# First attention of a four-block model: 32-row products in waves, two-bank maxima, products of zeros

### What is the reference?

```python
attn = jnp.einsum('bhnd,bhmd->bhnm', q, k) * scale
attn = jax.nn.softmax(attn, axis=-1)
out = jnp.einsum('bhnm,bhmd->bhnd', attn, v)
out = out.transpose(0, 2, 1, 3).reshape(B, N, C) @ Wo
x = x + gate_msa[:, None, :] * out
```

### What was edited?

Each product of the first attention now reads only its head's strip of 32 rows. One wave issues two scores and the two products for the maxima 13 pairs ahead; the four lie on four different strips and go to four banks. VectorE takes the maxima of two neighbouring banks in one instruction, with two pairs of banks (3 to 6). Scores, transposed maxima and all but the last spread sums take turns in banks 0 to 2, and the output moves to bank 7. After every second wave, with exceptions, two full-array bfloat16 products of zeros are issued, one after every pair of the lead-in. ScalarE copies the maxima row two exponentials later, and takes the logarithm of the sums one later. The second attention keeps its order.

```diff
+        slots = []
+        for h in range(NE // 2):
+            if h == 0:
+                slots.append(("turn", 0))
+            slots += [("score", 2 * h), ("score", 2 * h + 1)]
+            if h % 8 == 4 and h // 8 + 1 < NG:
+                slots.append(("turn", h // 8 + 1))
+            if h % 16 == 6 and h >= 16:
+                slots.append(("spread", h // 16 - 1))
+        slot_of = {use: n for n, use in enumerate(slots)}
...
+        def max_bank(p):
+            return BANKS + 2 * (p % 2)
...
+                    def take_slot(kind, n):
+                        at = slot_of[kind, n] - BANKS
+                        if at >= 0:
+                            last, m = slots[at]
+                            pe.wait_ge(s[{"score": "b_exp", "turn": "m_row", "spread": "o_log"}[last]], m + 1)
+                    def fill(begun):
+                        if begun:
+                            mm(ps[:, out_bank(v, 0), :], warm[:, 0:P], warm[:], start=False, stop=False)
+                        else:
+                            mm(ps[:, out_bank(v, 0), :], warm[:, 0:P], warm[:], start=True, stop=True)
+                    def wait_max_pair(p):
+                        if p % 8 == 0:
+                            i = p // 8
                             pe.wait_ge(s[f"stage{i % RING}"], (1 + HG) * 16 * (i // RING + 1))
-                        if n >= BANKS:
-                            pe.wait_ge(s["a_max"], n - BANKS + 1)
-                        mm(ps[:, BANKS + n % BANKS, :], qg[i % RING][:, qt * P:(qt + 1) * P], kg[i % RING][:, j, :],
-                           start=True, stop=True).then_inc(s["a_score"], 1)
+                        if p >= 2:
+                            pe.wait_ge(s["a_max"], p - 1)
+                    def max_product(p, u):
+                        i, qt, j = p // 8, p % 8 // 2, 2 * (p % 2) + u
+                        rows = slice(SP * j, SP * (j + 1))
+                        mm(ps[:, max_bank(p) + u, :], qg[i % RING][rows, qt * P:(qt + 1) * P],
+                           kg[i % RING][rows, j, :], start=True, stop=True).then_inc(s["a_score"], 1)
+                    def wave(h):
+                        i, kt, p = h // 8, h % 8 // 2, h + LAG // 2
+                        if h % 8 == 0:
+                            pe.wait_ge(s[f"mrow_in{i % 2}"], 32 * (i // 2 + 1))
+                        for e in (2 * h, 2 * h + 1):
+                            take_slot("score", e)
+                        if p < NE // 2:
+                            wait_max_pair(p)
+                        for u in range(2):
+                            e, j = 2 * h + u, 2 * (h % 2) + u
+                            rows = slice(SP * j, SP * (j + 1))
+                            mm(ps[:, score_bank(v, e), :], kg[i % RING][rows, j, kt * P:(kt + 1) * P], qg[i % RING][rows, :],
+                               start=True, stop=True).then_inc(s["b_raw"], 1)
+                        if p < NE // 2:
+                            for u in range(2):
+                                max_product(p, u)
...
                     if v != BOUNDED:
-                        for n in range(LAG):
-                            if n == 20:
+                        for p in range(LAG // 2):
+                            if p == 10:
                                 turn_max(0)
-                            a_block(n)
...
+                            wait_max_pair(p)
+                            for u in range(2):
+                                max_product(p, u)
+                            fill(False)
+                        for h in range(NE // 2 + 2):
+                            i = h // 8
+                            if h < NE // 2:
+                                wave(h)
+                            if h >= 3 and h % 2 == 1:
+                                values((h - 3) // 2)
+                            if h % 2 == 0 and h < NE // 2 and (h < 4 or (h - 4) // 2 % 8 != 7):
+                                for _ in range(2):
+                                    fill(h >= 4)
+                            if h % 8 == 4 and i + 1 < NG:
+                                turn_max(i + 1)
+                            if h % 16 == 6 and 2 <= i < NG:
+                                spread_sums(i // 2 - 1)
...
-                            if e % 16 == 8 and i + 1 < NG:
+                            if e % 16 == 10 and i + 1 < NG:
                                 m_row(i + 1)
-                            if e % 32 == 13 and i >= 2:
+                            if e % 32 == 14 and i >= 2:
                                 invert(i // 2 - 1)
```

VectorE's side for `v == 0`:

```diff
-                        dv.wait_ge(s["a_score"], n + 1)
-                        dst = mx[i % 2][:, c:c + 1]
-                        bank = ps[:, BANKS + n % BANKS, :]
+                        dv.wait_ge(s["a_score"], 2 * p + 2)
+                        dst = mx[i % 2][:, c:c + 2]
...
-                            V.tensor_reduce(dst, bank, AX.X, ALU.max).then_inc(s["a_max"], 1)
+                            V.tensor_reduce(dst, ps[:, max_bank(p):max_bank(p) + 2, :], AX.X, ALU.max).then_inc(s["a_max"], 1)
```

More of the change, by code:

```diff
@@ L223, in prob_of, with slot_bank, score_bank @@
             return prob[:, e % NPROB, :]
+        slots = []
[8 more added lines that the diff above has]
+        slot_of = {use: n for n, use in enumerate(slots)}
+        def slot_bank(kind, n):
+            return slot_of[kind, n] % BANKS
+        def score_bank(v, e):
+            return e % (2 * BANKS) if v == BOUNDED else slot_bank("score", e)
         def out_bank(v, r):
-            return 6 + r % 2 if v == BOUNDED else 6
+            return 6 + r % 2 if v == BOUNDED else 7
         def spread_bank(v, r):
-            return 6 + r % 2 if v == BOUNDED else 7
+            if v == BOUNDED:
+                return 6 + r % 2
+            return slot_bank("spread", r) if r < NR - 1 else 2 * BANKS
+        def max_bank(p):
+            return BANKS + 2 * (p % 2)
         def v_cols(i):
@@ L437, in softmax @@
                     ring = 2 * BANKS if v == BOUNDED else BANKS
-                    def a_block(n):
-                        i, qt, j = n // 16, n % 16 // 4, n % 4
-                        if n % 16 == 0:
-                            pe.wait_ge(s[f"stage{i % RING}"], (1 + HG) * 16 * (i // RING + 1))
-                        if n >= BANKS:
-                            pe.wait_ge(s["a_max"], n - BANKS + 1)
-                        mm(ps[:, BANKS + n % BANKS, :], qg[i % RING][:, qt * P:(qt + 1) * P], kg[i % RING][:, j, :],
-                           start=True, stop=True).then_inc(s["a_score"], 1)
+                    def take_slot(kind, n):
[3 more added lines that the diff above has]
+                            pe.wait_ge(s[{"score": "b_exp", "turn": "m_row", "spread": "o_log"}[last]], m + 1)
@@ L449, in turn_max @@
                     def turn_max(i):
                         pe.wait_ge(s["nm_lo"], i + 1)
[L452 to L455, removed]
+                        take_slot("turn", i)
                         for qt in range(TT):
-                            last = nc.tensor.transpose(ps[0:2 * HG, 7, qt * P:(qt + 1) * P],
+                            last = nc.tensor.transpose(ps[0:2 * HG, slot_bank("turn", i), qt * P:(qt + 1) * P],
@@ L465, in score @@
                         if e % 16 == 0:
[L466 to L469, removed]
+                            pe.wait_ge(s[f"stage{i % RING}"], (1 + HG) * 16 * (i // RING + 1))
                         if e >= ring:
                             pe.wait_ge(s["b_exp"], e - ring + 1)
-                        mm(ps[:, e % ring, :], kg[i % RING][:, j, kt * P:(kt + 1) * P], qg[i % RING][:],
+                        mm(ps[:, score_bank(v, e), :], kg[i % RING][:, j, kt * P:(kt + 1) * P], qg[i % RING][:],
                            start=True, stop=True).then_inc(s["b_raw"], 1)
@@ L511, in spread_sums @@
                         pe.wait_ge(s["o_copied"], r + 1)
-                        if r >= 1:
-                            pe.wait_ge(s["o_log"], r)
-                        pe.wait_ge(s["m_row"], min(2 * r + 4, NG))
+                        if r < NR - 1:
+                            take_slot("spread", r)
+                        else:
+                            pe.wait_ge(s["a_max"], NE // 2)
                         mm(ps[:, spread_bank(v, r), :], wt["sumwide"], osb[r % 2][:],
@@ new lines, in softmax @@
+                            wait_max_pair(p)
[15 more added lines that the diff above has]
+                                spread_sums(i // 2 - 1)
+                            if v == 0 and h == NE // 2 - 4:
+                                pe.wait_ge(s_bdiag, TT)
+                                mm(ps[:, BANKS, :], ones, diag[:], start=True, stop=True).then_inc(s_bspread, 1)
+                                pe.wait_ge(s_flag0, 3)
+                                mm(ps[:, BANKS + 1, 0:1], ones, over_all[:], start=True, stop=True).then_inc(s_over, 1)
+                    else:
```

(47 more changed lines are left out.)

### What does the profiler show before the change?

How to read it: one execution, slowest core, us unless ns; L and a number is a source line. 1 busy time by engine, 2 the same in 40 slices (tenths; PEclk the granted TensorE clock), 3 DMA queues, 4 the chain that set the end, 5 groups by cost and what they waited for, 6 DMA issues and landing times.

```text
span 353.9 us, 3984 instructions
## 1 busy us (share of the span) xinstructions
PE 318.6 (90%) x1390; PEld 151.0 (43%) x1390; DVE 229.2 (65%) x323; ACT 227.0 (64%) x353; POOL 24.1 (7%) x23
## 2 busy tenths in 40 slices
PE   8889989939999999999999989873999999997886
PEld 2656533424545545545533324341434444353332
DVE  2873231779987778878794120275899999995201
ACT  5358676330366777776797356387989898883280
POOL 9300330000000000000000000300000000000300
PEclk9899899975799999999999999997899999999999
DMA  7921900057302101101000000007752110000001
GB/s 285 404 98 22 334 2 0 17 164 246 110 2 61 61 5 59 62 4 60 2 4 1 0 0 2 0 22 211 252 163 66 44 52 26 2 0 2 0 1 65
DMA packets 11657, 25.75 MB, mean 73 GB/s; under 512 B 1968, under 2 KB 2096, under 8 KB 11120
## 3 DMA queue, kind: packets, MB, share of 16 engines
q1 hardware_dynamic: 11632, 25.43, 21.4%
HBM read 18.48 MB, written 8.91 MB: 77 GB/s over the span
## 4 chain that ended last, share of the span: by engine, by line
PE 52%; DVE 30%; ACT 9%; DMA 3%; issue 3%; SPq 2%; DVEq 0%; ACTq 0%
DVE prob L843 20%; PE ps L472 9%; PE ps L489 9%; PE ps L446 6%; PE ps L396 5%; PE ps L388 5%; PE ps L372 4%; PE ps L367 4%; DVE mx L777 3%; DMA kg<-split_k 2%; ACT lnv L1011 2%; PE ps L357 1%; ACT rstd L1013 1%; SPq L316 1%; PE ps L560 1%
## 5 line engine op out<-in xcount | busy, mean ns | idle before, releaser
L472 PE MATMUL ps<-qg,kg 128*128 128x512 f32 x256 | 95.4, 439 | 7.0 <-DVE vx L738 6.0
L777 DVE TENSOR_REDUCE mx<-ps 128x1 f32<-128x512 f32 x128 | 79.9, 684 | 17.4 <-PE ps L446 17.2
L1119 ACT ACTIVATE prob<-ps 128x512 f32<-128x512 f32 x128 | 67.3, 598 | 25.5 <-PE ps L472 25.1
L472 PEld LDWEIGHTS ps<-qg,kg 128*128 128x128 f32 x256 | 45.9, 193 | 67.9 <-ACT prob L1119 25.7
L843 DVE TENSOR_TENSOR prob<-prob,bias_k 128x2048 f32<-128x2048 f32 x32 | 70.9, 2279 | 3.6 <-ACT prob L1104 3.6
L489 PE MATMUL ps<-prob,vx 128*32 128x512 f32 x512 | 68.0, 604 | 2.4 <-DVE prob L843 1.0
L1104 ACT ACTIVATE prob<-ps 128x1024 f32<-128x1024 f32 x64 | 62.2, 1032 | 8.3 <-PE ps L472 5.6
L446 PE MATMUL ps<-kg,qg 128*128 128x512 f32 x128 | 55.9, 467 | 6.6 <-DMA kg<-split_k 6.2
L1208 POOL TENSOR_SCALAR state_b<-state,gate_b 128x512 f32<-128x512 f32 x10 | 15.6, 1566 | 309.0 <-DVE state L700 308.9
L446 PEld LDWEIGHTS ps<-kg,qg 128*128 128x128 f32 x128 | 26.4, 208 | 19.7 <-DVE mx L777 8.1
L388 PE MATMUL ps<-xm,weights 128*128 128x512 f32 x44 | 22.2, 640 | 5.7 <-DVE xm L688 3.8
(11 more groups left out here) (160 smaller groups left out, 285.6 us busy)
## 6 DMA issues: line engine op xcount, KB each, us to landing
qg<-split_q SPq DMA_DIRECT2D x16, 256.0 KB, 2.6
kg<-split_k SPq DMA_DIRECT2D x64, 64.0 KB, 2.3
weights<-weights_in SPq DMA_DIRECT2D x1, 2052.0 KB, 13.5
weights<-weights_in SPq DMA_DIRECT2D x1, 1536.0 KB, 8.8
bias_k<-bias_by_key SPq DMA_DIRECT2D x1, 1024.0 KB, 17.0
weights<-bias_by_query SPq DMA_DIRECT2D x1, 1024.0 KB, 4.9
split_q<-rows_q SPq DMA_DIRECT2D x2, 512.0 KB, 7.5
split_k<-rows_k SPq DMA_DIRECT2D x2, 512.0 KB, 8.5
```

Of the source, the lines that this page charges most:

```text
L472: mm(ps[:, e % ring, :], kg[i % RING][:, j, kt * P:(kt + 1) * P], qg[i % RING][:], start=True, stop=True).then_inc(s["b_raw"], 1)
L777: V.tensor_reduce(dst, bank, AX.X, ALU.max).then_inc(s["a_max"], 1)
L1119: A(prob_of(e), ps[:, e % ring, :], ACT.Exp).then_inc(s["b_exp"], 1)
```

### What were the times without the change?

| what | value |
|---|---|
| time, median of 3 runs | 357.36 us (355.23 to 358.65) |
| profiled execution: its own time, and its span | 355.69 us, 353.9 us |
| TensorE matmuls busy | 318.6 us (90%) |
| VectorE busy, ScalarE busy | 229.2 us (65%), 227.0 us (64%) |
| first attention's maxima, VectorE | 128 at 684 ns mean |
| first attention's exponentials, ScalarE | 128 at 598 ns mean |

### What did the forecast say?

TensorE was taken to pace the first attention, with the other engines the limit once strips overlap. Gains of 12 us with both kinds running and 3 in the tail, less one for waits, made 14: 343 us, range 335 to 354.

### Faster or slower?

Change in run time: -1.2%.

The changed kernel takes 352.75 us (median of 4 runs, 351.71 to 353.45) against 357.35: a ratio of 0.9883, interval 0.9836 to 0.993, or 4.6 us less. Its profiled execution took 353.45 us, with a span of 351.6.

The account below looks back on a forecast made before the run.

Parts of the forecast that it names:

- The overlap of the strips: First attention: four products on separate 32-row strips run together, cutting TensorE's part of a pair to about 1.1 us.
- the pace set on top of it: First attention, maxima and exponentials running together: 1.38 us a pair expected, against 1.61 before the change.
- waves that wait for both neighbours: First attention: counted with three score banks and a later maxima row in expecting 1.38 us a pair.
- the tail: Last 26 exponentials of the first attention, 177.3 to 195.8 us before the change: 3 us more gained.
- the half clock in the lead-in: Before the first exponentials: the stretch stays bound by VectorE, its clock at 0.50 for part of it.
- the part with both kinds: Maxima and exponentials together, 95.0 to 177.3 us before the change: 51 pairs times 0.23 gain 12 us.
- 1 for waits: One us counted as lost to waits, named beside the lead-in.
- The feared other side: Strips don't overlap, or the clock stays at 0.50: some 366 us; slower by over 1% had chance 0.12.
- The zeros were feared: If strips don't overlap or the clock stays at 0.50, products of zeros add about 0.2 us a pair.

### Why the forecast had the direction and the mechanism, and three times the gain

**The overlap of the strips was forecast and is the cause of the gain.** Before the change four products of 128 rows took TensorE 0.93 us, from 133.17 to 134.10 us of its trace:

```profile
133.17 0.40 PE L446 MATMUL ps<-kg,qg 128*128 128x512 f32 x1
...
134.10 0.39 PE L446 MATMUL ps<-kg,qg 128*128 128x512 f32 x1
```

A wave of four on four strips takes 0.43. With all else as changed and the products put back to 128 rows, the kernel took 369.03 us in place of 352.75: the overlap is worth 16.3 us, and without it the change would have been a loss. The Trainium skill, in "TensorE: Matmul & The Clock Gate" (Measured speedup vs the span model), gives 3.07 times for four tiles of 32 rows. Here it is 0.93 by 0.43, 2.2 times, so the trace shows less.

**The first step that failed is the pace set on top of it, 1.38 us a pair.** The forecast named the three score banks and waves that wait for both neighbours, and priced them too low. At the full clock the kernel made 1.46 us a pair (82 exponentials in 60 us). TensorE was busy 52.38 of those 60 us, VectorE 51.49, ScalarE 49.11: the work would have allowed more, and TensorE and ScalarE took turns. A wave needs two of three banks, so TensorE cannot run ahead before it issues a values block of 1.0 us, during which ScalarE runs out of scores; after the zeros TensorE waits for a bank, so that two waves with zeros between them lie 1.23 us apart, and 0.97 with five banks. Turned maxima and spread sums, which had bank 7 before, now take their turn in the same three; the copy of the maxima makes a wave 0.2 us late, six times. That the banks are the limit was shown by leaving out the late maxima: this alone changed nothing (353.73 us), and with it a fourth and fifth score bank gave 344.49 us, 9.2 us less, of which some 7 at like clock. The pace was then 1.36 us a pair: the 1.38 of the forecast is one for a ring that hardly waits. That five banks would give as much with the maxima in place is not shown; they need the banks themselves. The Trainium skill says in "TensorEngine Tiling (Array Packing)" (PSUM Bottleneck) that tiling speeds up TensorE but not the emptying of PSUM, which may become the bottleneck. The trace agrees in part: the limit is the number of banks, and not the speed of ScalarE, which empties them and was busy 49.11 of 60 us.

**The second is the tail, forecast 3 us shorter and 2.0 us longer** (18.5 to 20.5 us between the last maximum and the last exponential). The forecast gave no working for these 3 us. The 13 waves of the tail have no maxima to make, and there the strips have next to nothing to give: two products on two strips held TensorE 0.43 us, where two of 128 rows, at 0.23 each, took 0.46. The six pairs of zeros add some 2.6 us of work (an estimate, 0.44 us each). And the waves meet turned maxima and a spread sum in the same three banks, where the kernel before took any single bank as it came free. With five banks in the tail alone, and nothing left out, the tail took 18.3 us, about what it took before the change, and the kernel 349.14 us, 3.6 us less (2.0 between two executions of like mean clock).

**The lead-in: 1 us longer, as counted, but the clock held on.** The forecast left the half clock in the lead-in; it ran on into the waves. The granted clock stayed at 0.50 until after 104 us, where it had been back at 1.00 from 94 us. The first four waves took 1.7, 1.5, 1.7 and 2.5 us, 7.4 us where four at 1.46 take 5.8. With the old lead-in the kernel took 350.67 us, but in that profile the clock fell to 0.50 again from 97 to 103 us. Its four executions went from 352.03 us at a mean clock of 0.945 to 347.98 at 0.961. How much of the shortfall belongs to the clock is not settled: the first waves show 1.6 us, and that fastest execution would allow up to 4.8.

**The sum.** Forecast: 12 us from the part with both kinds, 3 from the tail, less 1 for waits, 14. In the two profiles: 7.1, minus 2.0, minus 1.0, which is 4.1 beside a median difference of 4.6. About half of the missing ten lies in the part with both kinds (4.9 us, of which the first four waves at the half clock, 7.4 us in place of four at 1.38, are 1.9) and half in the tail (5.0 us); five banks brought both down.

**The feared other side did not come: the strips overlap, and the zeros hold the clock in the waves.** The other side was that the strips don't overlap, or that the half clock stays, at some 366 us; with the products at 128 rows the kernel did take 369.03. The zeros were feared as 0.2 us a pair and cost nothing in three banks, because they lie in the wait for a bank. Without them among the waves the kernel took 359.78 us, at nearly the same pace at the full clock, with the half clock until after 110 us and again from about 187.

### What carries over to other kernels?

When one engine's work on a loop shrinks, write down next how far it can run ahead of the engine it feeds: banks in the ring, less those that one issue takes at once, less those lent to other uses. Engines with 49 to 52 us of work in 60 still wait if the ring holds one issue and a half; two more banks were worth 9.2 us here, and leaving out VectorE's late reductions nothing. Price each stretch by its own mix of instructions: four products in a wave gained 0.5 us, two gained almost nothing. Take a change of several parts apart in a run that puts back only its main part: here the overlap alone was worth 16.3 us, which the 4.6 us of the whole change don't show.

### What did the runs show of the hardware?

- Products on separate 32-row strips run together, but not at a quarter of the cost: a wave took 0.43 us before the next instruction, where one 128-row product took 0.23. Two products on two strips cost as much as four: at the half clock a pair of the lead-in held TensorE 0.73 us (93.58 to 94.31) and a whole wave 0.73 (97.36 to 98.09); at the full clock a wave of two in the tail took 0.43 us. The Trainium skill, in "TensorEngine Tiling (Array Packing)" (Key Properties), says that a change of tiling mode drains the engine. Nearly every wave here lies between instructions of other modes; no run separates this from the weight loads, 0.18 us at the head of each wave.
- A reduction over two banks took 1.22 us, and two over one bank 1.24 (four in 2.48): joining them gained VectorE nothing.
- Zeros that cost no time at the full clock were worth 7.0 us by keeping it: without them the granted clock rose to 1.00 only at about 112 us (the changed kernel: 105) and fell to 0.50 again at about 187, in the tail.
